# Attention kernel: VectorE's running sum of the probabilities taken in the same unit instead of one unit late

### What is the reference?

```python
qkv = xn @ w_qkv + b_qkv
...
scores = jnp.einsum('bhqd,bhkd->bhqk', q, k) * scale
attn = jax.nn.softmax(scores, axis=-1)
o = jnp.einsum('bhqk,bhkd->bhqd', attn, v)
...
o = _layernorm(o, gamma2, beta2)
o = o @ w_out + b_out
o = o + xn
```

### What does the change do?

In a unit u VectorE adds the probabilities of unit u itself; before, it added those of unit u-1. The order inside a unit stays addition, maximum, addition, maximum. In the units with a fold, both additions now stand ahead of the division, and the two maxima behind it. The two additions behind the last unit of a batch fall away, since their work is now in that unit. Every other engine's program is the same.

```diff
                 steps = max_steps(slot, u)
+                folds = u in FOLD and not (slot.first and u == LAG)
                 for i in range(2):
-                    if u or not slot.first:
-                        sum_block(slot, u - 1, i)
-                    if i == 0 and u in FOLD and not (slot.first and u == LAG):
+                    if i == 0 or not folds:
+                        sum_block(slot, u, i)
+                    if i == 0 and folds:
+                        sum_block(slot, u, 1)
                         q = FOLD[u]
                         if q < 0:
                             take_fold(slot.h - 1, NT - 1, slot.stores - 16 * NT // 2)
...
-                for i in range(2):
-                    sum_block(Slot(b + 1, 0, 0), -1, i)
                 output_norm(b, 2)
```

### Where does the old version spend its time?

How to read it: one execution, slowest core, us unless ns; L and a number is a source line. 1 busy time by engine, 2 the same in 40 slices (tenths; PEclk the granted TensorE clock), 3 DMA queues, 4 the chain that set the end, 5 groups by cost and what they waited for, 6 DMA issues and landing times. The chain is left out here.

```text
span 4137.7 us, 65030 instructions
## 1 busy us (share of the span) xinstructions
PE 3747.4 (91%) x16432; PEld 2860.6 (69%) x16432; DVE 3409.5 (82%) x5614; ACT 2716.1 (66%) x3973; POOL 2645.9 (64%) x1100
## 2 busy tenths in 40 slices
PE   5999999998899999998879999999888999999988
PEld 3677777766567776776657777777665777777766
DVE  6888878888788888888878888788887888888895
ACT  2676767776367677777627767677753776767774
POOL 4666766774466666667446666676735766766772
PEclk8999999999899999999989999999998999999999
DMA  2101001011300101002230010100222101010012
GB/s 94 24 19 22 18 14 21 16 56 69 113 19 19 22 19 21 17 16 63 70 102 20 19 21 19 22 18 16 61 82 90 20 19 22 18 22 19 16 59 72
DMA packets 245789, 151.76 MB, mean 37 GB/s; under 512 B 183952, under 2 KB 200336, under 8 KB 243344
## 3 DMA queue, kind: packets, MB, share of 16 engines
q1 hardware_dynamic: 245392, 147.18, 13.5%
HBM read 65.05 MB, written 48.23 MB: 27 GB/s over the span
## 5 line engine op out<-in xcount | busy, mean ns | idle before, releaser
L411 POOL TENSOR_TENSOR pl<-probs,ph 128x1024 fp32r<-128x1024 f32 x1024 | 2448.7, 2394 | 1141.7 <-ACT ph L526 1136.7
L522 ACT ACTIVATE probs<-ps 128x512 f32<-128x512 f32 x2048 | 1112.6, 595 | 818.9 <-DVE ps L691 669.4
L669 DVE TENSOR_REDUCE nm<-ps 128x1 f32<-128x512 f32 x2048 | 1397.5, 684 | 299.5 <-PE ps L995 291.4
L526 ACT ACTIVATE ph<-probs 128x1024 fp32r<-128x1024 f32 x1024 | 1085.8, 1060 | 65.0 <-PE ps L1025 31.9
L1024 PE MATMUL ps<-ph,v_hl 128*128 128x512 f32 x2048 | 847.2, 414 | 87.0 <-ACT ot L498 44.9
L995 PE MATMUL ps<-k_hl,q_hh 128*128 128x512 f32 x2048 | 737.2, 423 | 138.2 <-DVE nm L669 110.3
L1043 PE MATMUL ps<-q_hh,k_hl 128*128 128x512 f32 x2048 | 819.3, 400 | 34.7 <-issue 30.2
L1025 PE MATMUL ps<-pl,v_hl 128*128 128x512 f32 x2048 | 812.4, 397 | 0.0
L1044 PE MATMUL ps<-q_lm,k_h 128*128 128x512 f32 x2048 | 811.9, 396 | 0.0
L687 DVE TENSOR_TENSOR ps<-ps,probs 128x512 f32<-128x512 f32 x896 | 620.0, 692 | 34.6 <-ACT probs L522 16.0
L995 PEld LDWEIGHTS ps<-k_hl,q_hh 128*128 128x128 f32 x2048 | 378.4, 190 | 363.4 <-DVE nm L669 252.5
(11 more groups left out here) (103 smaller groups left out, 3168.0 us busy)
## 6 DMA issues: line engine op xcount, KB each, us to landing
xb<-in_x_dram SPq DMA_DIRECT2D x16, 1024.0 KB, 8.0
z_scratch<-xb SPq DMA_DIRECT2D x16, 1024.0 KB, 4.6
q_hh<-q_hh SPq DMA_DIRECT2D x128, 128.0 KB, 2.2
k_h<-k_hl SPq DMA_DIRECT2D x128, 128.0 KB, 2.3
vt<-z_scratch SPq DMA_DIRECT2D x64, 256.0 KB, 3.0
out_dram<-vt SPq DMA_DIRECT2D x64, 256.0 KB, 3.1
o_scratch<-o_st SPq DMA_DIRECT2D x112, 128.0 KB, 2.0
ob<-o_scratch SPq DMA_DIRECT2D x16, 896.0 KB, 7.9
```

Source lines behind the costliest of these rows:

```text
L411: nc.gpsimd.tensor_tensor(pl[:, u % 2, :], probs[:, u % 2, :], ph[:, u % 2, :], ALU.subtract).then_inc(pl_ready, 1)
L522: e = nc.scalar.activation(probs[:, u % 2, i * W:(i + 1) * W], ps[:, BANK_S[(2 * u + i + 64 * s) % 3], :], ACT.Exp, scale=SCALE).then_inc( ...
L526: nc.scalar.activation(ph[:, u % 2, :], probs[:, u % 2, :], ACT.Copy).then_inc(ph_ready, 1)
L669: nc.vector.tensor_reduce(nm4[:, q % 2, i, kc:kc + 1], ps[:, BANK_MX[n % 2], :], op=ALU.max, axis=AX.X, negate=True).then_inc(mx_free[n % ...
```

### How long did it take before?

| | |
|---|---|
| time, median of 3 | 4140.76 us (4140.37 to 4144.19) |
| the profiled execution | 4139.46 us, span 4137.7 us |
| TensorE busy | 3747.4 us (91%) |
| VectorE busy | 3409.5 us (82%) |
| ScalarE busy | 2716.1 us (66%) |
| GpSimd busy | 2645.9 us (64%) |
| `sum_block` on VectorE (L687) | 692 ns each |
| `reduce_max` on VectorE (L669) | 684 ns each, 1397.5 us in all |

### Did it help?

The kernel now needs 3.2% less time.

The changed kernel takes 4009.65 us (4009.19 to 4013.57), the kernel before 4142.48 us beside it; ratio 0.9681, 95% interval 0.9665 to 0.9698. TensorE's mean granted clock was 0.968 of full speed in the traced execution before and 0.966 after, so the clock gave none of it.

A forecast was written before the change was run, and what follows sets the result against it. TensorE was taken to set the pace in units with projections, VectorE in short ones. The terms -40 - 20 - 5 + 15 gave -50 us, so about 4090 us, range 4040 to 4140.

The forecast's parts named there:

- Step 1: ScalarE's 669.4 us wait for late additions matters only where probabilities reach TensorE late, which then waits for GpSimd's remainder.
- Step 2: TensorE's waits for GpSimd's remainder, 38.9 us by matmuls, up to 141.9 by weight loads: 40 us taken as gained.
- Step 3: In the folds, a second addition fills VectorE's wait at the division: 86 us of its time, 20 us reaching the end.
- Step 4: At the end of each batch two additions fall away, 4 x 1.4 us: some 5 us gained.
- Step 5: VectorE's first addition waits for its own unit's exponential where ScalarE copies first, over about 300 units: 15 us lost.
- The rival on the slow side: ScalarE late in most units, additions and maxima hold TensorE, 0.1 us in 1024 units: about 4200 us; slower, chance 0.12.
- the first term: The 40 us gain from TensorE waiting less for GpSimd's remainder once ScalarE's wait for late additions goes.
- the second: The 20 us gain in the folds from an addition put into VectorE's wait at the division, shortening TensorE's maxima waits.

### Why the prediction named the right causes and missed the size

**The main cause.** The change makes the kernel 132.8 us faster (3.2%), and most of that comes from ScalarE no longer standing behind VectorE's additions. ScalarE may overwrite a buffer of probabilities only when VectorE has added it up, and VectorE did so a unit late, between two maxima; ScalarE waited 669.4 us for it. With a third buffer of probabilities and VectorE's order untouched, 92 of the 133 us were gained; with ScalarE made, by one number in the changed kernel, to wait for an addition that stands as late in VectorE's stream as the old one did, 111 us were lost again, part of them because ScalarE and VectorE then waited for each other. The rest is the order in the units with a fold, where VectorE divides a finished block: both additions now stand ahead of the division and fill VectorE's wait there. That alone gained 42 us. The product of the two separate ratios is 0.9682, the whole change measured 0.9681.

**Step 1, the path from the wait to the end: right.** The forecast said that late exponentials matter where they make GpSimd's remainder, and so TensorE's product with V, late. TensorE's weight loads waited 141.9 us for the remainder before, 47.9 us after, 42.9 us with the third buffer, and 125.5 us when the wait was put back.

**Step 2, its size: the step that failed.** The forecast had two rows for the same stops, 38.9 us by the matmuls and up to 141.9 us by the weight loads, and took 40 us, close to the smaller row. The third buffer alone gave 92 us. There the weight loads' wait for the remainder fell by 99 us and their wait for ScalarE's copy of the finished output by 28, a second wait that the late ScalarE had lengthened and the forecast had left out, while the one for maxima rose by 15: 112 us net, against 92 of time. The matmul row of the wait for the remainder fell by 25 us. Neither row is the delay itself. A stop that the weight loads show as 0.71 us stood as 0.28 us in the matmul row, since a record of 0.39 us covers a spacing of 0.23, and it delayed the starts of the matmuls by 0.55 us. The same shows in the totals: with equal matmuls, TensorE's busy time fell by 59.4 us, most of it hidden idle time. The page Perfetto Trace Analysis of the Trainium skill, section Identifying the Most-Contended Engine, says that the busy share of matmuls is not a good measure of how close a kernel is to roofline, as they are pipelined, and names the busy share of the weight loads as one to use instead. The traces agree: with the same work in a span 3.1% shorter, the weight loads' share rose by 2.7 points (69.1% to 71.8%), and the matmuls' by only 1.4 (90.6% to 92.0%).

**Step 3, the folds: right in kind, half the size.** Forecast were 86 us of VectorE's time put into its wait at the division, of which 20 would reach the end. With the fold's order alone that wait fell by 91 us (200.0 to 108.7), and 42 us reached the end. On top of the kernel with all additions in their own unit, in which no exponential waits for VectorE, the same order gained 45 us, so none of this needs ScalarE's wait. The path is the one forecast: in the folds the second maximum ends 0.60 us behind the first instead of 1.20, and TensorE's wait for maxima fell by 31 us by the weight loads (252.5 to 221.9). The forecast scaled by 110.3 us of waits at maxima, again the matmul row.

**Step 4, the end of each batch: wrong, but small.** 5 us were counted for the two additions that fall away there. The stretch from the last unit of a batch to the first of the next did not shorten (147.7 us before, 148.2 after), so these additions were not on the path there.

**Step 5, the price: too high.** 15 us were charged for VectorE waiting for exponentials of its own unit. The waits of its additions for exponentials rose from 16.0 to 50.9 us, and the kernel with all additions in their own unit but the old order in the folds took 4054.22 us against 4048.22 us for the third buffer: 6 us, barely clear of the noise.

**The rival on the slow side** needed ScalarE late in most units. VectorE's additions waited for it in 28 places, because ScalarE itself had been freed by the same change. With ScalarE made to wait for the addition of the unit before, VectorE waited in 438 places for 118.2 us, and the kernel was 22 us slower than with the fold's order alone; even then it was not slower than before.

Together: 92 + 42 = 134 us where 40 + 20 + 5 - 15 = 50 were forecast. Of the missing 84 us, 52 are the first term and 22 the second; the other 10 are the price and the end of the batch, taken here as nothing.

What stays open is the price of the additions' new wait: the 6 us come from a comparison with a third buffer, and that kernel differs in more than this wait.

### What carries over to other kernels?

Where an engine must read a buffer before its writer may go on, place the reading in the reader's stream by when the buffer is wanted back, not only by when the reader has time; a reading that is one unit late costs a buffer, and here a third buffer bought most of the same gain. The Trainium skill's page Perfetto Trace Analysis (section Optimization Strategy) says that the same gap repeating on the engine that should be saturated can mean too few buffers; the third buffer, which took TensorE's 248 waits for the remainder down to 78 and gained 92 us, agrees. To price a wait of TensorE, do not take the matmuls' row, which showed 1.4 to 3.6 times less than the weight loads' row in the three waits here (44.9 against 63.8 us, 110.3 against 252.5, 38.9 against 141.9). Take the weight loads' row, which came nearer (112 us net for 92 of time with the third buffer, 40 for 42 with the fold's order), or the starts of the matmuls, which gave 126.9 us of the 129.8 by which the span fell. And where an engine waits inside its own stream (here at a division), put work that is already possible ahead of the wait: one addition of 0.69 us moved there in each fold gained 42 to 45 us.

### What did the runs show that was not expected?

The two parts added almost without a remainder, also stage by stage: in units 18 to 25 the third buffer gained 1.68 us and the fold's order 0.21, both together 1.74; in units 10 to 17 it was 0.40 and 0.61, together 1.03. And 716 us of ScalarE's waits for additions were worth 92 us at the end, about an eighth: most of it was slack. The waits lay almost evenly over the units, 374 us in units 2 to 17 and 342 us in units 18 to 1, but in the first half, where most units have projections beside them, removing them gained 0.67 us a slot, and in the second 2.48 us.
